# Graph attention on one Trainium2 core: masked scores kept in PSUM, and two probability copies moved between engines

## What was changed

DVE writes the masked scores back over the scores in their PSUM bank, and the exponential reads them there and writes `prob` in SBUF. PE's next scores therefore wait for the exponentials (`exp_done`) and no longer for the extremes (`max_made`), and their place in PE's program is now behind the product with v. The copies of the transposed probabilities out of PSUM change engines: those of heads 0 and 1 (of batch r - 1) are now on ACT, ahead of the copy of yT, and those of heads 2 and 3 on DVE, between its masking of heads 1, 2 and 3.

```diff
--- before.py
+++ after.py
@@ -695,7 +695,6 @@
             qk = sb("qk", [P, 2, 2 * T], F32, st)
             v = sb("v", [P, 2, C, D], F32, st)
             neg_max = sb("neg_max", [P, 2, C * HEADS], F32, st)
-
             prob = sb("prob", [P, 2, C, HEADS, T], F32, st)
             prob_sum = sb("prob_sum", [P, 2, C * HEADS], F32, st)
             inv_sum = sb("inv_sum", [P, 2, C * HEADS], F32, st)
@@ -866,10 +865,10 @@
                         if h == 0:
                             wait(act, inv_made, r - 1)
                         act.wait_ge(max_made, (r * HEADS + h + 1) * C)
+                        wait(act, s_probT, (r - 2) * 4 + h + 1)
                         for c in range(C):
                             col = c * HEADS + h
-                            p = prob[:, slot, c, h, :]
-                            ins = act.activation(p, p, ACT.Exp, scale=-1.0, bias=neg_max[:, slot, col:col + 1],
+                            ins = act.activation(prob[:, slot, c, h, :], bank[:, h, c * T:(c + 1) * T], ACT.Exp, scale=-1.0, bias=neg_max[:, slot, col:col + 1],
                                                  accum_out=prob_sum[:, slot, col:col + 1])
                         ins.then_inc(exp_done, 1)
 
@@ -886,6 +885,8 @@
                         act.wait_ge(s_o, r - 1)
                         wait(act, s_oT, r - 2)
                         act.activation(oT[:], bank[:, PSUM_O, 0:T], ACT.Copy).then_inc(oT_made, 1)
+                    probT_copy(r - 1, 0)
+                    probT_copy(r - 1, 1)
                     if here(r + 1):
                         act.wait_ge(s_yT, r + 2)
                         wait(act, s_v, r)
@@ -896,9 +897,7 @@
                         wait(act, s_scores, r)
                         act.activation(qk[:, nxt], bank[:, PSUM_QKV, :], ACT.Copy).then_inc(qk_made, 1)
                     scores_exp(r, slot, 1)
-                    probT_copy(r - 1, 2)
                     scores_exp(r, slot, 2)
-                    probT_copy(r - 1, 3)
                     if here(r):
                         act.wait_ge(s_v, r + 1)
                         wait(act, s_o, r - 1)
@@ -918,7 +917,7 @@
                     if here(r):
                         for c in range(C):
                             col = c * HEADS + h
-                            dve.tensor_tensor_reduce(prob[:, slot, c, h, :], bank[:, h, c * T:(c + 1) * T],
+                            dve.tensor_tensor_reduce(bank[:, h, c * T:(c + 1) * T], bank[:, h, c * T:(c + 1) * T],
                                                      masked[:, c, :], 1.0, 3.0e38, ALU.add, ALU.min,
                                                      neg_max[:, slot, col:col + 1]).then_inc(max_made, 1)
 
@@ -934,15 +933,14 @@
 
                     if here(r):
                         dve.wait_ge(s_scores, r + 1)
-                        wait(dve, s_probT, (r - 1) * 4)
                     if here(r - 2):
                         wait(dve, exp_done, (r - 1) * 4)
                         dve.reciprocal(inv_sum[:, slot], prob_sum[:, slot]).then_inc(inv_made, 1)
                     mask_and_max(r, slot, 0)
-                    probT_copy(r - 1, 0)
                     mask_and_max(r, slot, 1)
-                    probT_copy(r - 1, 1)
+                    probT_copy(r - 1, 2)
                     mask_and_max(r, slot, 2)
+                    probT_copy(r - 1, 3)
                     mask_and_max(r, slot, 3)
                     if here(r + LEAD):
                         dve.wait_ge(s_hT, r + LEAD + 1)
@@ -992,7 +990,7 @@
                 def scores(r, slot):
                     if here(r):
                         pe.wait_ge(qk_made, r + 1)
-                        wait(pe, max_made, r * HEADS * C)
+                        wait(pe, exp_done, r * HEADS)
                         for c in range(C):
                             for h in range(HEADS):
 
@@ -1006,9 +1004,9 @@
                     if here(n):
                         pe.wait_ge(exp_done, n * 4 + h + 1)
                         if h < 2:
-                            wait(pe, probT_act, n * 2 - 1 + h)
+                            wait(pe, probT_dve, n * 2 - 1 + h)
                         else:
-                            pe.wait_ge(probT_dve, n * 2 + h - 1)
+                            pe.wait_ge(probT_act, n * 2 + h - 1)
                         for kc in range(C):
                             for c in range(C):
                                 last = pe.transpose(bank[:, PSUM_PT + h % 2, kc * T + c * P:kc * T + (c + 1) * P],
@@ -1057,7 +1055,6 @@
                             last = pe.matmul(bank[:, PSUM_QKV, c * D:(c + 1) * D], yT[:, slot, c * P:(c + 1) * P],
                                              wqkv[:, 2 * D:3 * D], start=True, stop=True)
                         last.then_inc(s_v, 1)
-                    scores(r + 1, nxt)
                     if here(r - 1):
                         pe.wait_ge(probT_dve, r * 2)
                         pe.wait_ge(probT_act, r * 2)
@@ -1071,6 +1068,7 @@
                                 last = pe.matmul(bank[rows, PSUM_O, 0:T], v[:, nxt, kc, rows], probT[:, h, kc, :],
                                                  start=(kc == 0), stop=(kc == C - 1))
                         last.then_inc(s_o, 1)
+                    scores(r + 1, nxt)
 
                 batch_rounds(pe, batch_round)
```

## The program it belongs to

```python
def _L1_gnn_ref(h, W, adj):              # h: 32 x 256 x 128, adj: 256 x 256
    qkv = h @ W                          # 4 heads of 32
    ...
    mask = jnp.where(adj == 0, -jnp.inf, 0.0)
    scores = jnp.einsum('bhid,bhjd->bhij', q, k) / np.sqrt(HEAD_DIM) + mask
    attn = jax.nn.softmax(scores, axis=-1)
    out = jnp.einsum('bhij,bhjd->bhid', attn, v)
    return out.transpose(0, 2, 1, 3).reshape(Bn, Nn, OUT_DIM)
x = _layernorm(x + _L0_gnn_ref(x, adj, ...), axis=-1)
x = _layernorm(x + _L1_gnn_ref(x, W, adj), axis=-1)
```

## Baseline

| What | Value |
|---|---|
| Time, median of 3 runs | 614.79 us (614.53 to 620.62) |
| Profiled execution, its own time | 615.87 us |
| Span in the profile | 614.0 us |
| Attention stage | about the last 220 us of the span |
| ACT busy, 500 to 550 us | 47.12 of 50 us |
| PE busy, 500 to 550 us | 45.53 of 50 us |
| DVE busy, 500 to 550 us | 44.26 of 50 us |
| POOL busy, 500 to 550 us | 39.20 of 50 us |
| Granted PE clock, 500 to 550 us | 1.00 |

### Profiler output for the unedited kernel

The page is one execution under the profiler, slowest core; times in us unless marked ns, Lnnn a source line. Parts: engine busy times, 40 slices in busy tenths (PEclk is TensorE's granted clock), DMA queues, the critical chain, the costliest instruction groups (busy, mean ns, idle before and its releaser), DMA issues. The chain is left out here.

```text
span 614.0 us, 12824 instructions
## 1 busy us (share of the span) xinstructions
PE 535.9 (87%) x3655; PEld 432.5 (70%) x3655; DVE 441.6 (72%) x1271; ACT 451.6 (74%) x1090; POOL 315.0 (51%) x376
## 2 busy tenths in 40 slices
PE   2899997887999989999999964899998899889883
PEld 2799986654777879988777852676777677767662
DVE  1567763898478766787557753788888888888872
ACT  2577865887677667676567641999999999999992
POOL 1455540555244433343324228568787877787536
PEclk9999998999899999999999995999999999999998
DMA  8700000000000000000000000011111111111101
GB/s 230 228 2 2 0 2 1 1 0 1 1 0 0 1 0 1 1 2 0 1 1 0 1 1 17 30 33 36 36 35 43 43 34 34 43 43 34 44 19 34
DMA packets 18341, 15.88 MB, mean 26 GB/s; under 512 B 1248, under 2 KB 15488, under 8 KB 18304
## 3 DMA queue, kind: packets, MB, share of 16 engines
q1 hardware_dynamic: 17664, 15.14, 7.9%
q10 hardware_dynamic: 640, 0.28, 0.3%
HBM read 7.03 MB, written 4.19 MB: 18 GB/s over the span
## 5 line engine op out<-in xcount | busy, mean ns | idle before, releaser
L872 ACT ACTIVATE prob<-prob,neg_max 128x256 f32<-128x256 f32 x256 | 126.8, 500 | 0.7 <-DVE neg_max L921 0.6
L418 ACT ACTIVATE gate<-bank,bias_half 128x512 f32<-128x512 f32 (+2 forms) x164 | 108.1, 674 | 10.6 <-DVE hid L531 8.0
L543 PE MATMUL bank<-h_hi,w_hi 128*128 128x512 f32 (+3 forms) x230 | 91.7, 399 | 11.2 <-ACT gate L418 8.6
L344 POOL TENSOR_TENSOR ax_lo<-hid,ax_hi 128x512 fp32r<-128x512 f32 (+2 forms) x32 | 46.7, 1460 | 94.7 <-DVE ax_hi L535 94.7
L921 DVE CUSTOM_DVE_ANT_0 prob<-bank,masked 128x256 f32<-128x256 f32 x256 | 93.6, 414 | 1.3 <-PE bank L1000 1.3
L344 POOL TENSOR_TENSOR h_lo<-hid,h_hi 128x512 f32 (+3 forms) x34 | 51.0, 1501 | 81.3 <-DVE h_hi L535 81.3
L544 PE MATMUL bank<-h_lo,w_hi 128*128 128x512 f32 (+3 forms) x230 | 90.3, 392 | 0.0
L545 PE MATMUL bank<-h_hi,w_lo 128*128 128x512 f32 (+3 forms) x230 | 90.1, 392 | 0.0
L531 DVE SCALAR_TENSOR_TENSOR hid<-gate,h1b 128x512 f32<-128x512 f32 (+1 forms) x66 | 57.3, 868 | 38.4 <-ACT h1b L425 24.2
L425 ACT ACTIVATE h1b<-cell 128x512 f32<-128x512 f32 (+1 forms) x66 | 39.9, 615 | 51.6 <-DVE cell L521 39.1
L1014 PE MATMUL bank<-ident,prob 128*128 128x128 f32 x512 | 71.0, 276 | 2.0 <-DVE probT L929 1.7
(11 more groups left out here) (104 smaller groups left out, 1253.1 us busy)
## 6 DMA issues: line engine op xcount, KB each, us to landing
y_in<-res SPq DMA_DIRECT2D x32, 128.0 KB, 2.0
out_dram<-result SPq DMA_DIRECT2D x32, 128.0 KB, 1.8
res<-in_x_dram SPq DMA_DIRECT2D x1, 512.0 KB, 7.9
adj_nat<-in_adj_dram SPq DMA_DIRECT2D x1, 256.0 KB, 3.3
wqkv<-in_L_gnn_W_dram SPq DMA_DIRECT2D x1, 192.0 KB, 6.0
wg<-in_L_gnn_Wg_dram ACTq DMA_DIRECT2D x2, 64.0 KB, 5.3
bg_rows<-in_L_gnn_bg_dram ACTq DMA_DIRECT2D x2, 64.0 KB, 7.1
res<-in_x_dram SPq DMA_DIRECT2D x3, 0.5 KB, 11.8
```

Source lines behind the costliest of these rows:

```text
L344: pool.tensor_tensor(dst, full, hi.bitcast(F32), ALU.subtract).then_inc(lo_done[slot], 1)
L418: act.activation(gate[:, slot, g, w], bank[:, slot * GATES + g, w], ACT.Tanh, bias=b, scale=1.0 if g == 2 else 0.5).then_inc(gate_done[slo ...
L543: pe.matmul(out_ap, lhs_hi, rhs_hi, start=start, stop=False)
L872: ins = act.activation(p, p, ACT.Exp, scale=-1.0, bias=neg_max[:, slot, col:col + 1], accum_out=prob_sum[:, slot, col:col + 1])
```

## A guess before measuring

A serial loop through PE, ACT and DVE was to bound the attention round at about 10.0 us instead of 6.83. Growth of 3.2 us times 32 rounds, about 100 us, added to 614.8, gave 715 us, between 693 and 742.

## Measured

Change in run time: +21.0%.

| | Median | Runs | Profiled execution | Span in the profile |
|---|---|---|---|---|
| Before | 614.66 us | 4 (614.52 to 620.62) | 615.87 us | 614.0 us |
| After | 746.44 us | 4 (739.91 to 748.17) | 739.91 us | 738.1 us |

The ratio is 1.210, with a 95% interval of 1.201 to 1.219: the change costs about 132 us.

What follows compares the result with a forecast made beforehand.

Steps and rivals of the forecast that it cites:

- The path of the loop: Attention round: scores, transposes, ACT copies, yT, qk projection, DVE copies and maskings, add, v product, next scores form one serial loop.
- The length of the loop: Attention round: terms sum to 9.93 us, about 10.0 with hand-overs and overlaps, against 6.83 before.
- The wait for the exponentials: Before PE's next scores: the exponentials end at about 9.3 us in the loop, so their wait is not the last.
- The clock: PE's attention matmuls: durations from the profile before, a round growing 3.2 us, times 32 about 100 us; no clock term.
- The other side, 589 us: Attention stage: waits hide behind other batches, eight exponentials a round fall 0.1 us each on ACT; faster by over 1%, 0.02.

## Afterwards

### Why the prediction was wrong in its size

The main cause of the measured slowdown: the new order ties PE, ACT and DVE into one serial loop of 9.99 us a round, where a round took 6.83 us before. A second cause stands on the first: in this loop PE waits so much that its granted clock falls in part of the rounds. With PE's longest wait filled by five useless matmuls and nothing else changed, the clock stayed at 1.00, every steady round was 9.99 us, and the kernel took 713.14 us. So of the 132 us that the change costs, about 97 us (713.14 - 615.91 of the kernel before on the same chip) are the loop, and about 33 us (746.44 - 713.14) are the clock; the two add up to 130, as the times come from different chips, with 614.66 and 615.91 us for the kernel before.

- **The path of the loop: right.** It was said to run from the scores over the transposes of head 0, two ACT copies, yT, the qk projection, head 2's transposes, DVE's alternating copies and maskings, and its add to the v product, and from there to the next scores. The trace after shows a wait at each of these hand-overs: ACT 1.48 us for the transposes, PE 1.01 us for yT, DVE 2.39 us for head 2, PE 2.71 us for the add.
- **The length of the loop: right.** 10.0 us was said, and 9.99 us was measured, in 14 of the first 25 intervals after the change and in all 25 with the wait filled. Times 32 rounds, 3.16 us of growth make 101 us; the run with the wait filled shows 97.
- **The wait for the exponentials: right that it is not the last one.** It was said to end at about 9.3 in the loop of 10.0. In the trace the last exponential ends at 550.19, while the v product, behind which the scores now stand, runs on until the scores begin at 550.81. With the PSUM part (masked scores and exponentials in PSUM, and the next scores' wait for the exponentials) taken out of the whole change the undisturbed round shrank by 0.08 us only, and the kernel took 738.51 us, 8 us less.
- **The clock: the step that failed.** The prediction took every PE duration from rounds in which PE waited little and ran at a granted clock of 1.00, and added "3.2 us; times 32 rounds". It had no term for a fall of the clock. The same v product took 1.07 us in one round and 1.94 us in the next, the scores 1.15 and 2.09, the transposes 1.04 and 1.90, and all of them lie on the loop. A round hit in full lasted 12.8 us instead of 10.0. This put the time at 746.44 us, above the range's upper end of 742; without it, 713.14 us stands beside the 715 forecast. The page "TensorE: Matmul & The Clock Gate" of the Trainium skill, section "HAM oscillation — how this bites in real kernels", describes such a fall: when PE waits long enough between bursts of matmuls it falls back to half rate, and the next burst starts slow. The trace agrees in part: slow matmuls stand right behind the 2.71 us wait in 11 of the first 25 intervals, and in the other 14 the same wait left them fast.
- **The other side, 589 us: exponentials that gain 0.1 us each on a full ACT, waits hidden.** Neither held. The exponential took 476 ns from PSUM against 500 ns from SBUF, a quarter of that gain, and the masking on DVE became longer by more than that (448 ns against 414 ns); ACT's share of the span fell to 61%.

Which part of the change is to blame has no simple answer. The PSUM part alone took 738.39 us, the exchange of the copies alone 718.57 us, the later scores alone 654.85 us, against 617.86 us before. Each costs time by itself, by the waits in its trace: the first makes the next scores wait for ACT's last exponential, the second puts PE's projection behind two ACT copies and DVE's maskings behind PE's later transposes (its undisturbed round is 9.16 us), the third puts the next scores behind ACT's last copy and the v product (its round is 7.91 us). Undoing the PSUM part leaves the loop of the other two standing; undoing one of those two alone was not run.

What stays open: why the clock falls behind one wait of 2.71 us and not behind the next, equal one. In the trace after, intervals with and without the fall follow the same waits. In the kernel with the PSUM part alone nearly every round had the fall, behind waits of about 2.8 us: its v products took 1.52 to 1.94 us in all rounds but the last two (1.07). In the kernel with only the copies exchanged the clock fell in most rounds, with PE waits of about 1.0 and 1.9 us in each, and the kernel with only the scores moved kept 1.00 in its steady rounds, with a wait of 1.62 us in each. So the longest wait alone does not tell which rounds fall, and the runs give no sharper condition. Also open is how much of the cost of each part alone is its loop and how much the clock.

### What to carry to other kernels

In a software pipeline on engines that run in order, follow one round of every proposed order until it comes back to its start. Here the longest such loop gave the round, 10.0 us reckoned and 9.99 measured, and busy shares (94% on ACT) did not. The costs of edits that each close a loop did not add: taking out the one that was dearest alone gave back 8 of 132 us. When the loop leaves PE waiting for microseconds, price its matmuls at the lower clock for part of the rounds too (here 1.94 us in place of 1.07 for one product), and give the sum a term for it.

### What the runs showed of the hardware

- Waits of 2.71 us on PE in a round of 9.99 us took the granted clock down in 11 of the first 25 intervals (2.37 us ahead of the first of them); work that is of no use to the result but fills the wait to 0.54 us kept it at 1.00 and made the kernel 33 us faster. With a PE wait of 1.62 us in a round of 7.91 us, and PE busy 38.74 of 50 us, it also stayed at 1.00. With PE waits of 1.01 and 1.87 us in each round (the copies exchanged alone) it was 0.87 over 50 us.
- With masked scores and exponentials in PSUM and nothing else changed, PE waited 2.76 us for the last exponential, the scores behind it took 2.09 us in place of 1.15, and the rounds lasted 10.3 to 11.0 us. At full clock such a round would take about 8.9 us, an estimate from a round of 10.55 us whose slow stretch took 3.98 us in place of 2.35.
- An f32 matmul of 128x256 added on PE took 0.45 us at a granted clock of 1.00 (eight in 3.62 us), and it stands in the trace as two records.
- DVE's masking with both the score operand and the result in PSUM took 448 ns for 128x256, against 414 ns with the result in SBUF; the exponential of the same shape took 476 ns from PSUM against 500 ns from SBUF.
